# A graph network layer on 8192 nodes: x turned in the first three blocks instead of block by block

## The edit

The turns of x are tied to steps 1, 4, 7, ... 46 (`1 + 3 * b.k`) instead of the second step of each block, on TensorE, ScalarE and GpSimd alike, so all sixteen are done within the first three blocks (48 steps). `xT` has sixteen buffers instead of two; they lie where `parts` lies, which is written for the first time after block 3. The copy therefore doesn't wait any more for `weigh` of two blocks before. `sums` and `state`, which lay on `xT`, get the place that it had.

```diff
@@ class Plan
         self.by_first = {b.first: b for b in self.visit}
+        self.by_turn = {1 + 3 * b.k: b for b in self.visit}
@@ build_gnn
         v["parts"] = put("parts", [P, C, 2, D], F32R)
+        v["xT"] = [put(f"xT{k}", [P, BANK], F32, at=parts_at + k * BANK * 4) for k in range(K)]
@@ build_gnn
         temps = place[0]
-        v["xT"] = put("xT", [P, 2, BANK], F32)
+        v["sums"] = put("sums", [P, BANK], F32)
+        v["state"] = put("state", [P, BANK], F32)
         v["weighed"] = put("weighed", [P, BANK], F32)
         v["count"] = put("count", [P, BANK], F32)
         v["junk"] = put("junk", [P, CPS * BANK], BF16)
-        v["sums"] = put("sums", [P, BANK], F32, at=temps)
-        v["state"] = put("state", [P, BANK], F32, at=temps + 2048)
@@ gpsimd_program
-        block = plan.by_first.get(n - 2)
+        block = plan.by_turn.get(n - 1)
         if block and block.k + 2 < plan.K:
             pool.wait_ge(v["s_x_turned"], block.k + 1)
             load_rows(block.k + 2)
@@ scalar_program
     def keep_turned_x(block):
         act.wait_ge(v["s_x_turned"], block.k + 1)
-        if block.k >= 2:
-            act.wait_ge(v["s_weighed"], 2 * (block.k - 1))
-        sc.copy(v["xT"][:, block.k % 2, :], ps[:, TURN, :]).then_inc(v["s_x_turned_kept"], 1)
+        sc.copy(v["xT"][block.k][:, :], ps[:, TURN, :]).then_inc(v["s_x_turned_kept"], 1)
@@ scalar_program
-        if block := plan.by_first.get(n - 2):
+        if block := plan.by_turn.get(n - 1):
             keep_turned_x(block)
@@ tensor_program
-        if block := plan.by_first.get(n - 1):
+        if block := plan.by_turn.get(n):
             turn_x(block)
@@ vector_program, weigh
-            ve.tensor_tensor(out=v["weighed"][half, :], in0=ps[half, o, :], in1=v["xT"][half, k % 2, :],
+            ve.tensor_tensor(out=v["weighed"][half, :], in0=ps[half, o, :], in1=v["xT"][k][half, :],
                              op=ALU.mult).then_inc(v["s_weighed"], 1)
```

## The program it belongs to

```python
Ax = adj @ x
outer = R_CONST * sum(x * Ax, axis=1, keepdims=True)
h = layernorm(x + F_CONST - B_CONST * x - outer)
...
A = adj - diag(adj)
sums_plus, sums_minus = (A > 0) @ h, (A < 0) @ h       # node support
edge_output = gru_cell(concat(sums_plus, sums_minus), h, ...)
e_plus, e_minus = leaky_relu(concat(...) @ a)          # one logit a row and sign
att = softmax(where(A > 0, e_plus, where(A < 0, e_minus, NEG_INF)))
node_output = gru_cell((att * A) @ (h @ W_gat), h, ...)
out = layernorm(h + diag(adj) * edge_output + diag(adj) * node_output)
```

## The kernel as it stood

| what | before |
| --- | --- |
| median of 3 runs | 1598.35 us (1598.14 to 1606.41) |
| the profiled execution | 1604.3 us, span 1602.5 us |
| TensorE (PE) busy | 1475.4 us, 92% of the span |
| VectorE (DVE) busy | 1117.0 us, 70% |
| ScalarE (ACT) busy | 1147.5 us, 72% |
| GpSimd (POOL) busy | 220.8 us, 14% |
| moved by DMA | 450.46 MB, mean 281 GB/s |
| mean granted TensorE clock | 0.979 |
| chain that ended last | PE 74%, DMA 12%, DVE 5%, ACT's queue 3% |

### Its profile

One profiled execution on the slowest core, in us unless ns is written; L12 is line 12 of the kernel. 1 busy time (PEld: TensorE's weight loads), 2 busy tenths in 40 slices (PEclk: granted clock), 3 DMA queues, 4 the chain that ended last, 5 costly groups with the idle time before them and its releaser, 6 DMA issues.

```text
span 1602.5 us, 18816 instructions
## 1 busy us (share of the span) xinstructions
PE 1475.4 (92%) x7182; PEld 639.9 (40%) x7182; DVE 1117.0 (70%) x802; ACT 1147.5 (72%) x1307; POOL 220.8 (14%) x301
## 2 busy tenths in 40 slices
PE   0788887999989999999999999899999999999993
PEld 0222222333324444444444444344444445444442
DVE  2487878767775855856727364988888798878752
ACT  0776766878868878878778786677776777777761
POOL 3000000000010000000000000113232233333333
PEclk9999999999999999999999999999999999999995
DMA  9999999899986987987668677998999989899910
GB/s 269 268 367 364 356 359 343 288 331 333 350 290 199 334 277 250 334 280 238 221 210 295 204 249 269 308 324 293 301 307 295 303 288 293 286 315 306 306 32 8
DMA packets 240270, 450.46 MB, mean 281 GB/s; under 512 B 24496, under 2 KB 24512, under 8 KB 240176
## 3 DMA queue, kind: packets, MB, share of 16 engines
q1 hardware_dynamic: 122256, 219.20, 42.3%
q10 hardware_dynamic: 114048, 219.17, 40.8%
q0 software_dynamic: 3872, 10.85, 2.2%
HBM read 443.94 MB, written 5.24 MB: 280 GB/s over the span
## 4 chain that ended last, share of the span: by engine, by line
PE 74%; DMA 12%; DVE 5%; ACTq 3%; issue 2%; ACT 1%; POOL 1%; SPq 0%; POOLq 0%; DVEq 0%
PE ps L781 21%; PE ps L792 17%; PE ps L809 15%; DMA ring<-in_adj 12%; PE ps L788 7%; PE ps L820 3%; DVE ring L984 3%; ACTq L309 2%; PE ps L827 2%; ACTq L300 1%; PE ps L884 1%; PE ps L865 1%; PE ps L903 1%; PE ps L916 1%; PE ps L909 1%
## 5 line engine op out<-in xcount | busy, mean ns | idle before, releaser
L984 DVE STREAM_TRANSPOSE ring<-ring 128x2048 f32<-128x2048 f32 x416 | 932.4, 2284 | 143.5 <-DMA ring<-in_adj 128.5
L576 ACT ACTIVATE mask<-ring 128x2048 fp32r<-128x2048 uint32 x256 | 487.2, 1904 | 126.0 <-PE ps L809 54.7
L573 ACT ACTIVATE signs<-ring 128x2048 bf16<-128x2048 f32 x160 | 305.5, 1910 | 111.1 <-DVE ring L984 83.1
L788 PE MATMUL ps<-ring,xh 128*64 128x512 f32 x1280 | 319.1, 620 | 37.6 <-DVE ring L984 35.2
L781 PE MATMUL ps<-ring,xh 128*128 128x512 f32 x744 | 347.3, 609 | 0.0
L809 PE MATMUL ps<-mask,parts 128*128 128x512 f32 x1024 | 312.5, 439 | 0.0
L792 PE MATMUL ps<-ring,xh 128*64 128x512 f32 x1280 | 294.3, 601 | 4.4 <-DVE ring L984 4.4
L809 PEld LDWEIGHTS ps<-mask,parts 128*128 128x128 f32 x1024 | 186.3, 188 | 105.1 <-issue 67.2
L781 PEld LDWEIGHTS ps<-ring,xh 128*128 128x128 f32 x744 | 134.4, 191 | 164.0 <-issue 163.1
L582 ACT ACTIVATE junk<-ring 128x2048 bf16<-128x2048 f32 x96 | 181.9, 1894 | 0.0
L792 PEld LDWEIGHTS ps<-ring,xh 128*64 128x64 f32 x1280 | 84.8, 137 | 171.8 <-issue 159.6
(11 more groups left out here) (160 smaller groups left out, 950.3 us busy)
## 6 DMA issues: line engine op xcount, KB each, us to landing
ring<-in_adj SPq DMA_DIRECT2D x208, 1024.0 KB, 13.5
ring<-in_adj ACTq DMA_DIRECT2D x208, 1024.0 KB, 13.9
partial_sums<-sav POOLq DMA_DIRECT2D x12, 256.0 KB, 7.1
sav<-partial_sums POOLq DMA_DIRECT2D x12, 256.0 KB, 7.6
xn<-in_x POOLq DMA_DIRECT2D x16, 128.0 KB, 6.5
out<-yo POOLq DMA_DIRECT2D x16, 128.0 KB, 5.9
xh<-in_x SPq DMA_DIRECT2D x8, 128.0 KB, 19.1
xh<-in_x ACTq DMA_DIRECT2D x8, 128.0 KB, 20.4
```

The costliest lines, as they stand in the source:

```text
L573: sc.activation(v["signs"][n % 2][:, :, :].rearrange(chunked, i=Q), at, ACT.Sign, accum_out=v["sign_sum"][:, column:column + 1]).then_inc( ...
L576: sc.activation(v["mask"][:, n % 2, :, :].rearrange(chunked, i=Q), at.bitcast(U32), ACT.Sign, accum_out=v["seen"][:, column:column + 1]).t ...
L788: last = mm(o, xh[:, c, 0, :], rhs, start=step.opens and i < 2, stop=end and i >= CPS - 2, skip_group_check=True)
L984: ve.transpose(square, square).then_inc(v["s_turned"], 1)
```

## Timing with the edit

The kernel needs nearly the same time, 0.36% more.

| what | before | after |
| --- | --- | --- |
| median of 18 runs each | 1600.37 us (1591.07 to 1606.41) | 1605.66 us (1599.86 to 1612.54) |
| ratio | | 1.0036, 95% interval 1.0022 to 1.0051 |
| span of the profiled execution | 1602.5 us | 1598.1 us |

The kernel is 0.36% slower, about 5.8 us; 1592.0 us was forecast, 1586.5 to 1600.0 us.

The account below looks back on a forecast made before the run. The prediction took the adjacency stream to bound the kernel until about 280 us and TensorE to limit after 420 us; 8.3 us returned against 2.6 us of traffic gave -5.7 us, forecast 1592.0 us, range 1586.5 to 1600.0 us.

Parts of the forecast that it names:

- a step that was put at nothing: On ScalarE: its sixteen copies and the new buffers move no wait that the prediction saw on the path.
- The return of the late turns: After 420 us, where TensorE is the limit: eight turns moved away return 8 x 1.04 = 8.3 us.
- four turns between 280 and 420 us: Four turns, 4.2 us, whose return was called doubtful, since the stream limits again right after them.
- the sum that it chose: Stream limits to 430 us: 2.6 us of added loads against 8.3 us returned, -5.7 us; preferred to -8.2 us.
- What isn't absorbed is the traffic: Row loads come early, into the stream-bound stretch: six added before 430 us, some 0.43 us each, 2.6 us.
- I expect them to be absorbed: In the first three blocks, thirteen more turns, 13.5 us, fit into TensorE's idle time.
- the 20 us of idle TensorE: In the first three blocks: TensorE idles about 14% of some 150 us, or 20 us, to take the added turns.
- strongest way to the other side: Added turns hold up release of the ring's regions: +13.5 us, with 2.6 us traffic against 8.3 us returned, about 1606 us.

## Afterwards

### Why the prediction was wrong

**The main cause of the loss isn't in the work that was moved, and it meets a step that was put at nothing.** The prediction said that ScalarE's sixteen copies and the new buffers move no wait on the path. The changed kernel takes 1.0036 of the time before (1.0022 to 1.0051; 1.0044 in a second series). With twelve idle semaphore increments ahead of ScalarE's loop, and nothing else changed, it takes 1.0002 (0.9981 to 1.0024): 1600.61 us instead of 1607.18 us beside it, 6.6 us. So the place of ScalarE's instructions decides over these 6.6 us. The buffers have no part in it: with them, and the turns put back to their old steps, the kernel took 1.0006 of the time before (0.9979 to 1.0033).

The traces place 4.6 of the 6.6 us in block 6, which takes 54.7 us without the shift and 50.1 us with it. Without it ScalarE issues its half of one unit 0.25 us late, beside the load of an 8 KB packet of instructions, and the stream runs at 205 to 218 GB/s for about 2 us. TensorE then idles 2.7 us longer between 350 and 400 us, and its granted clock falls: 0.97 instead of 1.00 there. With the shift ScalarE issues on time and the stream comes up at once. All four traces of kernels with every turn early and no shift have this block at 54.7 to 56.6 us, the seven others at 49.7 to 50.8 us.

The change altered ScalarE's program (copies earlier, waits gone) and so where loads of instructions fall. No term of the prediction held that, and none could be read from the rows of before. That the load of instructions is what holds up the issue is inferred, since no run moves the load alone, and the packet starts 0.7 us behind the late issue, not ahead of it. What speaks for it is that behind the first 100 us a packet of instructions follows every late issue of ScalarE in the eleven traces, and that the shift removes all four of the changed kernel. The remaining 2 us aren't placed. The kernel before wasn't timed with such a shift; its block 6 takes 50.5 us, so that this loss at least isn't in it.

**The return of the late turns: right in kind, somewhat too large.** The prediction took 8.3 us back from the turns of blocks 8 to 15, 1.04 us each. A kernel without any load or turn of x after block 2 took 0.9962 of the time before (0.9933 to 0.9991), 6.1 us less; the interval holds 8.3 us. Where TensorE sets the pace, a block without its turn is 0.8 us shorter, not 1.04: blocks 11, 12, 14 and 15 take 59.2 and 69.8 us in that kernel instead of 60.0 and 70.6 us, which would make 6.4 us for eight. In two traces of the changed kernel blocks 7 to 15 take 525.5 and 528.5 us instead of 535.3 us. The prediction also speaks of four turns between 280 and 420 us where its own rows show three (48 records at 16 a turn); the sum that it chose doesn't use them.

**"What isn't absorbed is the traffic": right in kind, too small.** It was put at 2.6 us, six loads at 0.43 us, on the argument that loads which stood before 430 us were paid already. With ScalarE's program shifted alike, the changed kernel with its loads takes 1600.61 us and with loads for two blocks only 1595.17 us: 5.4 us for fourteen loads, 0.39 us each, though the scatter of the runs leaves 2 to 8 us. The size of one load was right; the step that failed is the count, six instead of fourteen. From 80 to 190 us the transfers never rest, and each of the eleven loads that come into that stretch shows as a trough of the stream, wherever it stood before. What the loads returned by leaving their old places is part of the 6.1 us above; no run takes it apart.

**"I expect them to be absorbed", of the turns: it held, within the measurement.** The kernel with all turns early, two loads and the shift takes 0.9971, the one without early or late turns and loads 0.9962: 1.4 us for 13.5 us of turns, from two series whose intervals reach 4 to 5 us to either side. Their margin is small, as the 20 us of idle TensorE said: with every turn done twice, 16.6 us more, 0.9995 became 1.0034. That pair was measured without the shift.

**The sum.** With these sizes it is -6.1 + 5.4 + 1.4 = +0.7 us against the forecast -5.7 us, each term uncertain by 3 to 5 us: no gain, as the shifted kernel shows (1.0002). With the 6.6 us that the place of ScalarE's instructions costs it is +7.3 us, near the 5.8 and 6.4 us measured in two series. So two things were wrong: the loads' count and the somewhat smaller return turned a small gain into none, and an accident of the program's layout, which the range had no room for, turned none into a loss; the second is the larger. The prediction's strongest way to the other side, turns that hold up the ring and cost 13.5 us, named a time close to the measured one (1606 us); since the turns cost little, that is luck.

**What stays open.** Kernels that differ in ScalarE's program can differ by this accident too, and some price may be off by it. The price of the loads comes from two kernels shifted alike, which are both free of the loss in block 6. The early loads without the early turns cost more, 9.1 us for thirteen, with a granted clock of 0.92 instead of 0.97 between 80 and 190 us; fourteen further loads on top took that kernel from 1.0029 to 1.0047 only. Why their price differs wasn't pursued.

### What to carry to other kernels

Work that moves from an engine's bound stretch into another one's pays there with everything that it brings along: count all the transfers that come into a stretch in which transfers never rest, wherever they stood before. When a change of half a per cent comes out on the wrong side and the stages don't say why, shift the program of the engine that issues transfers by a few idle instructions and time it again, the kernel before as well, before the change is judged; a difference of 6.6 us came from that here. And a delay of a quarter of a microsecond is worth following to its end: here it grew to 4.6 us through the stream, TensorE's wait and its clock.

### What the runs showed of the hardware

Not expected: the page of the profile has instructions as transfers of their own, 36 packets of 8 KB on q14 and 58 of 16 KB on q8 (0.29 and 0.95 MB), and in block 6 one of the 8 KB packets goes along with issues of ScalarE that come 0.25 us late and with a trough of the stream from about 370 to 205 GB/s. In the trough the queue that was issued on time doesn't fill in for the late one. From 350.3 to 352.2 us it moved 189 packets in 98.1% of the 16 engines' time, 158 ns each, beside 19 of the late queue; with the shift it moved 172 in 53.8%, 95 ns each, beside 163.

The Trainium skill ("Runtime: NRT & Kernel Launch", section "Instruction fetch mechanics") says that an engine's instructions are refilled in blocks through a DMA queue of its own, and that crossing a block costs little and is mostly hidden. Three of the changed kernel's four late issues agree with that: their blocks take the same time with and without the shift. The one in block 6 doesn't, where the queues had run empty and the stream limits: the block takes 54.7 us, and 50.1 us when twelve instructions moved the load from 348.6 to 341.9 us.

Loads of rows can cost more than their share of the DMA engines. With thirteen early loads and no early turns the kernel took 9.1 us longer, 0.70 us a load, where eleven of them took 5.2% of 110 us, 0.52 us each. The granted clock of TensorE from 80 to 190 us was 0.92, with 0.97 in the run without either; its levels in the records are 2.4 and 1.2 GHz. The falls follow stretches in which TensorE waited for the stream: in that run it was busy 10.99 of the 16 us from 80 to 96 us, and was granted 0.57 of its clock from 96 to 100 us.
